# Splitting the first chunk of a CIN kernel in two and building both by TensorE selection

### What is the reference?

```python
e = stack([tbl_f[ids[:, f]] for f in range(39)], axis=1)     # (2048, 39, 16)
def _cin_layer(x0, xk, W, b):
    out = einsum('bhd,bmd,shm->bsd', xk, x0, W) + b[None, :, None]
    return relu(out)
x1 = _cin_layer(e, e, W1, b1)      # W1 (128, 39, 39)
x2 = _cin_layer(e, x1, W2, b2)     # W2 (128, 128, 39)
z = concatenate([x1.sum(-1), x2.sum(-1)], -1)
h = relu(concatenate([z, dense_ctx], 1) @ W_top1 + b_top1)   # 272 -> 512
h = relu(h @ W_top2 + b_top2)                                # 512 -> 256
y = h @ W_top3                                               # 256 -> 1
```

### Which lines change?

Chunk 0 (16 rows) becomes chunks 0 and 1 of 8 rows each, so there are eleven chunks and the tiles are the same. Both get their copies from TensorE (`select`): chunk 0 before the first bank, chunk 1 behind bank 1. A selection now puts copies 0 to 2 in one bank, from which ScalarE takes them in one copy, and copies 3 and 4 in another. Six wide banks of tiles 0 to 2 are computed earlier in the order of banks; the 24 banks of those three periods stay the same in number. Three of the five pieces of W2's low part are now made behind VectorE's first bank, where two were. The passes ahead of the first selection go from 11 and 1 to 6. The loads of W2's last three pieces are issued after the gathers of chunk 0 (one) and chunk 1 (two).

```diff
...
-WHOLE = 5
+WHOLE = 6
 TR = P // D
-CHUNK_ROWS = [2 * TR] * 4 + [4 * TR] * 6
+NEAR = 2
+CHUNK_ROWS = [TR] * NEAR + [2 * TR] * 3 + [4 * TR] * 6
 ROWS_PER_CORE = sum(CHUNK_ROWS)
 NQ = len(CHUNK_ROWS)
 MAXC = max(CHUNK_ROWS) * D
 ROW0 = [sum(CHUNK_ROWS[:q]) for q in range(NQ)]
+X1_AT = [MAXC - TR * D] * NEAR + [0] * (NQ - NEAR)
...
-FIRST = 5
+FIRST = 6
...
+KEPT_BANK, OTHER_BANK = [0, RING - 1], [1, Z2]
...
+FIRST_PERIODS = ["CCCCWWW", "CWCWCWCWWW", "CWCWCWC"]
 PERIOD = "WCWWCWCWCW"
 LAST_PERIOD = [4, 6, 7, 5, 8, 9]
...
+wide = []
 for p in range(NT):
     SLOT0.append(len(SLOTS))
     chain = [(p, n) for n in CHAIN]
-    wide = [(p - 1, n) for n in WIDE] if p > 0 else []
-    for kind in PERIOD:
-        of = chain if kind == "C" else wide
-        if of:
-            SLOTS.append(of.pop(0))
+    wide += [(p, n) for n in wide_of(p)]
+    for kind in FIRST_PERIODS[p] if p < len(FIRST_PERIODS) else PERIOD:
+        SLOTS.append((chain if kind == "C" else wide).pop(0))
+    assert not chain
...
-NEXT_MULTIPLY_AT = [7] * KT
-NEXT_AT = [11] * KT
+SELECT_AT = 1
+NEXT_MULTIPLY_AT = [0, 11]
+NEXT_AT = [5, 16]
+NEXT_TURN_AT = [5, 15]
+NEXT_KEEP_AT = [5, 16]
+NEXT_RELU_AT = [5, 17]
+NEXT_SPLIT_AT = [3, 15]
...
-WARM = 11
-NEAR = 4
-LAST_LOW_AT = 1
+WARM = 6
+LOW_W2_AT = {0: 2, 1: 3, 3: 4}
...
-            sp.wait_ge(near, 16 * NEAR)
-            sp.wait_ge(gathered[0], 16 * (GATHERS[0] - NEAR))
-            for i in range(FIRST_LOADS, PIECES):
-                load_w2(i)
-            for q in range(1, NQ):
+            for q in range(NEAR):
+                sp.wait_ge(gathered[q], 16 * GATHERS[q])
+                for i in [FIRST_LOADS] if q == 0 else range(FIRST_LOADS + 1, PIECES):
+                    load_w2(i)
+            for q in range(NEAR, NQ):
...
-            def keep_tile(g):
-                act.wait_ge(picked, g + 1)
-                act.copy(fac[:, 0, g, 0:cols(0)], ps[0:KR, g, 0:cols(0)]).then_inc(kept, 1)
+            def keep_tiles(q):
+                act.wait_ge(picked, 2 * q + 1)
+                act.copy(fac[:, q, 0:KEPT, 0:cols(q)],
+                         ps[0:KR, KEPT_BANK[q], 0:KEPT * cols(q)].rearrange("p (g n) -> p g n", g=KEPT)).then_inc(kept, 1)
...
-            for i in range(EARLY_PIECES):
-                high_w2(i)
-            for g in range(KEPT):
-                keep_tile(g)
-            keep_x0(0)
-            high_w2(EARLY_PIECES)
+            high_w2(0)
+            keep_tiles(0)
+            high_w2(1)
             act.wait_ge(b1_in, 16)
             relu_x1(0)
-            for i in range(EARLY_PIECES + 1, PIECES):
-                high_w2(i)
-            load_groups(SHARED[0])
+            keep_x0(0)
+            high_w2(2)
+            high_w2(3)
+            keep_tiles(1)
+            high_w2(4)
             for s in range(NS):
                 t, n = SLOTS[s]
-                if s == SHARED_AT:
-                    load_groups(SHARED[1])
+                if s in SHARED_AT:
...
+            def multiply_near(q, e):
                 f, g = EDGES[e]
-                n = cols(0)
+                n = cols(q)
+                dve.wait_ge(kept, q + 1)
+                if e == 0:
+                    wait(dve, x1_sum, q)
                 if g < KEPT:
-                    dve.wait_ge(kept, g + 1)
-                    later = fac[:, 0, g, 0:n]
+                    later = fac[:, q, g, 0:n]
                 else:
-                    dve.wait_ge(kept, KEPT)
-                    dve.wait_ge(picked, g + 1)
-                    later = ps[0:KR, g, 0:n]
-                dve.tensor_tensor(pair[:, e, 0:n], later, fac[:, 0, f, 0:n], ALU.mult).then_inc(first_pair_set, 1)
+                    dve.wait_ge(picked, 2 * q + 2)
+                    later = ps[0:KR, OTHER_BANK[q], (g - KEPT) * n:(g - KEPT + 1) * n]
+                dve.tensor_tensor(pair[:, e, 0:n], later, fac[:, q, f, 0:n], ALU.mult).then_inc(first_pair_set, 1)
...
+            low_w2(0)
             for e in range(KT):
-                multiply_first(e)
-            low_w2(EARLY_PIECES)
+                multiply_near(0, e)
+            low_w2(1)
             split_x1(0)
             sum_x1(0)
-            for i in range(EARLY_PIECES + 1, PIECES - 1):
-                low_w2(i)
...
-                if k == LAST_LOW_AT:
-                    low_w2(PIECES - 1)
+                if k in LOW_W2_AT:
+                    low_w2(LOW_W2_AT[k])
                 if k == LOW_W1_AT:
                     low_w1()
                 for i, e in due("multiply", k):
-                    multiply(i, e)
+                    if i < NEAR:
+                        multiply_near(i, e)
+                    else:
+                        multiply(i, e)
...
+            def select(q):
+                pe.wait_ge(gathered[q], 16 * GATHERS[q])
+                if q > 0:
+                    pe.wait_ge(x0_set, q)
+                each = GATHERS[q] * D
+                for g in range(GROUPS):
+                    at, i = (KEPT_BANK[q], g) if g < KEPT else (OTHER_BANK[q], g - KEPT)
+                    for j in range(PER):
+                        n = min(each, cols(q) - j * each)
+                        dst = ps[0:KR, at, i * cols(q) + j * each:i * cols(q) + j * each + n]
+                        mm = pe.matmul(dst, pick[:, g, j, :], emb[:, GATHER0[q] * D:GATHER0[q] * D + n], start=True, stop=True)
+                    if g in (KEPT - 1, GROUPS - 1):
+                        mm.then_inc(picked, 1)
...
+                if s == KEPT_BANK[1]:
+                    pe.wait_ge(kept, NEAR)
...
-            pe.wait_ge(near, 16 * NEAR)
-            keep_warm(1, 4, X1)
             pe.wait_ge(pick_set, GROUPS)
-            pe.wait_ge(gathered[0], 16 * (GATHERS[0] - NEAR))
-            each = GATHERS[0] * D
-            for g in range(GROUPS):
-                for j in range(PER):
-                    mm = pe.matmul(ps[0:KR, g, j * each:(j + 1) * each], pick[:, g, j, :], emb[:, 0:each], start=True,
-                                   stop=True)
-                mm.then_inc(picked, 1)
-            turn_x0(0)
+            select(0)
             pe.wait_ge(w1_sum, 1)
             for e in order_of(0):
                 contract(0, e)
+            turn_x0(0)
             turns = 1
             for s in range(NS):
                 t, n = SLOTS[s]
@@ -954,6 +974,8 @@
                     pe.wait_ge(low_set, q + 1)
                 low_pass(s)
+                if s == SELECT_AT:
+                    select(1)
...
```

More of the change, by code:

```diff
@@ L110 @@
 PIECES = 5
-EARLY_PIECES = 2
 FIRST_LOADS = 2
@@ L186 @@
         for e in range(KT):
-            plan("multiply", NEXT_MULTIPLY_AT[e] if q == 0 else at((MULTIPLY_AT if q == 1 else AHEAD_MULTIPLY_AT)[e]), (q + 1, e))
+            plan("multiply", NEXT_MULTIPLY_AT[q] if q < 2 else at((MULTIPLY_AT if q == 2 else AHEAD_MULTIPLY_AT)[e]), (q + 1, e))
     else:
@@ L197 @@
         plan("low_pair_first", TILE0[q] + 2, (q + 1, HALVES[1]))
-    ats = NEXT_AT if q == 0 else [at(k) for k in (FIRST_AT if q + 1 < FIRST else SPLIT_AT if q + 1 == FIRST else SPREAD_AT)]
+    ats = [NEXT_AT[q]] * KT if q < 2 else [at(k) for k in (FIRST_AT if q + 1 < FIRST else SPLIT_AT if q + 1 == FIRST else SPREAD_AT)]
     for e, k in zip(order_of(q + 1), ats):
         plan("contract", k, (q + 1, e))
-    turn = at(TURN_X0_AT) if q > 0 else 10
+    turn = at(TURN_X0_AT) if q > 1 else NEXT_TURN_AT[q]
     plan("turn_x0", turn, q + 1)
-    plan("keep_x0", turn + 2, q + 1)
-    plan("relu_x1", ats[-1] + 1, q + 1)
-    plan("split_x1", ats[-1] + (1 if q + 1 < FIRST else 2), q + 1)
+    plan("keep_x0", turn + 2 if q > 1 else NEXT_KEEP_AT[q], q + 1)
+    plan("relu_x1", ats[-1] + 1 if q > 1 else NEXT_RELU_AT[q], q + 1)
+    plan("split_x1", ats[-1] + (1 if q + 1 < FIRST else 2) if q > 1 else NEXT_SPLIT_AT[q], q + 1)
 for t in range(NT):
@@ L212 @@
     plan("layer1_z1", at, m)
-SHARED, SHARED_GROUPS = [1, 2], [1, 3]
-SHARED_AT = 14
+SHARED, SHARED_GROUPS = [2, 3], [1, 3]
+SHARED_AT = {9: 2, 20: 3}
 EARLY_GATHERS = 12
@@ L295, in cin_kernel @@
         rows_set = sem("rows_set")
-        near = sem("near")
         gathered = [sem(f"gathered{q}") for q in range(NQ)]
@@ L362, in loads @@
         def loads(q):
-            return (q + 1) // 2
+            return q // 2
         def chunks_of_rows(n):
@@ L393, in shifted @@
         def shifted(q, g):
-            start = ((q - 1) * 2 * M + START[g]) * LONG
+            start = ((q - NEAR) * 2 * M + START[g]) * LONG
             return bass.AP(fields.tensor, start, [[LONG, M], [STEP[g] * LONG, PER], [1, cols(q)]])
@@ L429, in _ @@
                     third = emb[j * M:(j + 1) * M, GATHER0[q] * D:GATHER0[q + 1] * D]
-                    sp.dma_start(fields[q - 1, :, j * each:(j + 1) * each].rearrange("(c i) n -> i c n", c=2),
+                    sp.dma_start(fields[q - NEAR, :, j * each:(j + 1) * each].rearrange("(c i) n -> i c n", c=2),
                                  third.unsqueeze(1).broadcast_to([M, 2, each])).then_inc(fields_out[u], 16)
```

(73 more changed lines are left out.)

### What does the profiler show before the change?

One profiled execution on the slowest core, in us unless ns is written; L12 is line 12 of the kernel. 1 busy time (PEld: TensorE's weight loads), 2 busy tenths in 40 slices (PEclk: granted clock), 3 DMA queues, 4 the chain that ended last, 5 costly groups with the idle time before them and its releaser, 6 DMA issues.

```text
span 325.4 us, 5089 instructions; the slowest of 8 cores (321.4 to 325.4 us)
## 1 busy us (share of the span) xinstructions
PE 310.5 (95%) x1358; PEld 232.5 (71%) x1358; DVE 284.5 (87%) x756; ACT 239.4 (74%) x848; POOL 189.6 (58%) x204
## 2 busy tenths in 40 slices
PE   8968979998998999899999999999999999999997
PEld 3546657786666677677777778687777776788786
DVE  3449989999998988899889898999999988999992
ACT  1236467877667877797888787978797889888971
POOL 6836765567654988978858895878273531111110
PEclk9999999999999999999999999999999999999999
DMA  6453123115018302300150015000500000000000
GB/s 161 109 179 88 28 72 78 22 26 162 5 31 235 100 5 67 116 3 5 27 156 3 7 23 159 3 7 6 164 13 0 2 2 0 0 1 3 0 0 2
DMA packets 14588, 16.82 MB, mean 52 GB/s; under 512 B 4342, under 2 KB 9557, under 8 KB 14559
## 3 DMA queue, kind: packets, MB, share of 16 engines
q1 hardware_dynamic: 11159, 15.32, 16.1%
q0 software_dynamic: 2880, 0.69, 2.7%
q10 hardware_dynamic: 520, 0.48, 0.6%
HBM read 15.21 MB, written 1.26 MB: 51 GB/s over the span
## 4 chain that ended last, share of the span: by engine, by line
PE 71%; DVE 19%; issue 5%; ACT 3%; POOL 0%; DVEq 0%; another core or an unknown queue 0%; POOLq 0%; ACTq 0%
PE ps L911 18%; PE ps L918 16%; PE ps L912 16%; PE ps L843 10%; DVE lanes L721 9%; DVE lanes L733 7%; PE ps L924 4%; ACT ps L616 2%; PE ps L878 1%; DVE pair L646 1%; PE ps L855 1%; PE ps L869 1%; PE ps L838 1%; PE ps L825 1%; PE ps L840 1%
## 5 line engine op out<-in xcount | busy, mean ns | idle before, releaser
L616 ACT ACTIVATE ps<-ps,x 128x128 f32<-128x128 f32 x760 | 209.1, 364 | 56.6 <-PE ps L918 46.5
L911 PE MATMUL ps<-w2h,x1h 128*128 128x512 f32 (+1 forms) x320 | 146.0, 456 | 5.7 <-DVE lanes L733 3.2
L733 DVE TENSOR_TENSOR lanes<-ps,lanes 128x512 f32<-128x512 f32 x190 | 130.3, 686 | 12.6 <-ACT ps L616 7.9
L918 PE MATMUL ps<-w2h,x1l 128*128 128x512 f32 (+1 forms) x320 | 123.7, 388 | 0.8 <-DVE x1l L670 0.4
L912 PE MATMUL ps<-w2l,x1h 128*128 128x512 f32 (+1 forms) x320 | 123.6, 386 | 0.0
L458 POOL DMA_INDIRECT emb<-table,rows x90 | 94.0, 1045 | 32.5 <-issue 20.8
L721 DVE SCALAR_TENSOR_TENSOR lanes<-ps,x,lanes 128x128 f32<-128x128 f32 x360 | 101.5, 345 | 3.6 <-PE ps L918 2.6
L911 PEld LDWEIGHTS ps<-w2h,x1h 128*128 128x128 f32 x320 | 60.2, 188 | 32.0 <-DVE lanes L733 10.7
L912 PEld LDWEIGHTS ps<-w2l,x1h 128*128 128x128 f32 x320 | 60.4, 189 | 15.3 <-issue 7.7
L489 POOL TENSOR_TENSOR lanes<-lanes 128x256 f32<-128x256 f32 x31 | 23.3, 750 | 81.8 <-DVE lanes L733 81.4
L918 PEld LDWEIGHTS ps<-w2h,x1l 128*128 128x128 f32 x320 | 60.0, 188 | 13.9 <-DVE x1l L670 0.8
(11 more groups left out here) (58 smaller groups left out, 134.2 us busy)
## 6 DMA issues: line engine op xcount, KB each, us to landing
fac<-fields SPq DMA_DIRECT2D x30, 234.0 KB
w2f<-w SPq DMA_DIRECT2D x4, 512.0 KB
emb<-table,rows POOLq DMA_INDIRECT x90
fac<-fields SPq DMA_DIRECT2D x11, 117.0 KB
fields<-emb SPq DMA_DIRECT2D x18, 53.6 KB
wt1s<-wt SPq DMA_DIRECT2D x1, 768.0 KB, 6.7
wt2s<-wt SPq DMA_DIRECT2D x1, 512.0 KB, 6.9
fac<-fields ACTq DMA_DIRECT2D x4, 117.0 KB
```

Source lines behind the costliest of these rows:

```text
L616: act.activation(lane, lane, ACT.Copy, scale=x0[:, t, m:m + 1]).then_inc(scaled, 1)
L733: dve.tensor_tensor(own, bank(s), own, ALU.add).then_inc(added, 1)
L911: pe.matmul(dst, part_of_x1(x1h, t), w2h[:, w], start=True, stop=False)
L918: pe.matmul(dst, part_of_x1(x1l, t), w2h[:, w], start=False, stop=True).then_inc(bank_full, 1)
```

### How fast was the old version?

| | us |
|---|---|
| median of 3 runs (lowest to highest) | 328.89 (328.05 to 331.98) |
| the profiled execution | 327.23 |
| its span, slowest core (5) | 325.4 |
| spans of the 8 cores | 321.4 to 325.4 |
| busy in the span: TensorE / VectorE / ScalarE / GpSimd | 310.5 / 284.5 / 239.4 / 189.6 |
| share of the chain that ended last: TensorE / VectorE | 71% / 19% |
| granted TensorE clock, every core | 1.000 |

### What happened to the run time?

New time over old: 1.0308, so slower.

| | before | after |
|---|---|---|
| median, us (lowest to highest) | 328.6 (328.05 to 331.98, 4 runs) | 339.25 (338.27 to 340.71, 4 runs) |
| profiled execution, us | 327.23 | 339.58 |
| spans of the 8 cores, us | 321.4 to 325.4 | 327.2 to 337.4 |
| granted clock by core | 1.000 | 0.965 to 0.995 |

The ratio is 1.0308, 95% interval 1.024 to 1.0376: the change makes the kernel 3% slower, by about 10.6 us. Ratios leave out executions in which one half of the chip (cores 0 to 3, or 4 to 7) ended over 1% later than the other at a lower clock; in the runs of the split kernel with 11 warm passes that was nearly every execution, with cores 0 to 3 the late ones, so no ratio is given for them, their time is the median of all executions, and the two halves of the chip stand apart.

The account below looks back on a forecast made before the run. The change acts through the start, with VectorE then TensorE the limit behind it: 5.3 less 3.5 less 1, about 1 us, to 3 without the stall, perhaps 0.5 more from smoothing; about 2.4 us faster, 326.5 us, range 322.5 to 330.0.

Parts of the forecast that it names:

- What VectorE gains early should reach the end nearly whole: Behind the first bank: VectorE, later TensorE, is the limit, both following a ring of six banks, so early gains last.
- The start was to come 4 to 6.7 us earlier: Second layer's first pass, at 24.24 us before: 17.5 us if VectorE's 2.53 us issue stall goes, 20 us if it stays.
- the 17.5 to 20 us that were forecast: Estimated begin of the second layer's first pass: 17.5 us without VectorE's 2.53 us stall, 20 us with it.
- The work moved behind the first bank: On busy VectorE: a piece of W2's low part, seven products of chunk 1, one split and sum; 3.5 us.
- One more piece of W2's low part: VectorE behind the first bank: a third piece of W2's low part is made there, 1.2 us.
- The seven products: VectorE behind the first bank: chunk 1's seven products, half the old ones with their fixed cost, 1.7 us.
- The split and sum: VectorE behind the first bank: one more split and sum, 0.6 us.
- The wait for the second selection and its copy: VectorE behind the first bank waits 0 to 2 us for chunk 1's selection and copy; 1 us in the sum.
- The earlier wide banks: Wide banks moved ahead keep VectorE's sum of work and only smooth it, perhaps 0.5 us more gain.
- The sum itself: Net gain: 5.3 less 3.5 less 1, about 1 us, to 3 us if VectorE's stall goes; about 2.4 us faster overall.
- the case that the stall goes: VectorE's 2.53 us stall called issue disappears at the start: first pass at 17.5 us, net gain 3 us.
- The way to the other side: TensorE idles, first passes at half speed; second selection stalls VectorE behind ScalarE's copies waiting for W2: 5 us, 331.5 us; slower by over 2%: 0.04.

### Why was the prediction wrong?

The forecast was 326.5 us, 2.4 us faster; the kernel came out 10.6 us slower. The main cause: VectorE's stretch from its first chain operation to the end of its work on the 34th of 320 banks grew from 36.2 to 46.9 us (medians of the eight cores), while its first chain operation came only 0.8 us earlier (24.2 to 23.4 us), and everything behind that takes the same 262 us in both kernels. The stretch grew by 5.3 us of work, most of it moved there by the split, and by 5.6 us of waiting, most of it for banks of TensorE in the new order and for a load that was issued too late. On cores 4 to 7, at 11 warm passes (the other four stood still for some microseconds at the start, as told below), the split alone made the stretch 6.2 us longer, the new order on top of it 1.0 us, and issuing chunk 3's loads ahead of bank 20 instead of 17 another 3.4 us.

Each part of the change, run alone, was a loss in time too: the new order of banks 4.0 us (1.0123 of the time before), 6 warm passes instead of 11 2.6 us (1.0079), and the split of chunk 0 2.5 us on the four cores that ran it undisturbed and about 7.5 us in the kernel's time.

- **What VectorE gains early should reach the end nearly whole: right, with the sign turned.** The median remainder behind the 34th bank differs by 0.2 us between the kernels; TensorE is busy 75.14 of 76 us from 224 to 300 us, against 75.13.
- **The start was to come 4 to 6.7 us earlier: failed; it was 0.8 us.** Two errors. The baseline, a first bank at 24.24 us, was read from the slowest core of one execution, which alone had stood still for 2.5 us; the first bank of the other seven began at 20.98 to 22.33 us, and their first chain operations at 23.5 to 24.9 us against that one's 26.8. And the shorter start was priced at full clock. With 11 warm passes the first bank came at 18.2 to 19.4 us on the undisturbed cores, inside the 17.5 to 20 us that were forecast, and the first chain operation at 20.3 to 20.4 us, some 4 us earlier; with 6, the clock of 0.50 took 3 us of it back. The first selection took 3.2 us on every core with 11 passes, and 4.2 to 6.1 us on seven of the eight with 6.
- **The work moved behind the first bank, put at 3.5 us: too small, 5.3 us.** One more piece of W2's low part was reckoned where two came (1.2 us in the stretch before, 3.7 after). The seven products were put at 1.7 and took 1.6 us. The split and sum were put at 0.6 us, and 0.5 us came on the other products.
- **The wait for the second selection and its copy, put at 0 to 2 us: about right on most cores.** VectorE waited 1.0 us for it on the middle core, and 3.4 us on the slowest, where the selection ran at half clock. But it was the only wait in the sum. VectorE's idle time in the stretch went from 1.4 to 7.0 us on the middle core: 2.0 us went to a load that wasn't looked at (ScalarE issues chunk 3's copies ahead of bank 20, and VectorE wants them behind its eighteenth bank), and 2.7 us to banks of TensorE, which VectorE didn't wait for before. With the loads ahead of bank 17 the kernel's time fell by 3.7 us, and the spans of the undisturbed cores by 3.1.
- **The earlier wide banks were only to smooth VectorE's work, for perhaps 0.5 us more: wrong in sign, and the step that left out the waits on TensorE's banks.** VectorE's operations are the same, but the order alone, on the kernel before, made the stretch 3.5 to 4 us longer: wide banks need ScalarE first, and they ran into its work for the next chunk and its two DMA issues (1.6 us), until TensorE stood 2.85 us for a product behind them; later VectorE waited 2.5 us for TensorE's banks. A sum of busy time can't price an order; the waits at the point where three engines' plans meet must be looked at.
- **The sum itself.** 6.7 us off the start less 3.5 less 1 is 2.2 us, not 3, for the case that the stall goes; the 3 needs a wait of nothing. The forecast of 2.4 us was a little too high by its own terms.
- **The way to the other side, half the warm passes and a stall at the second selection, 5 us: real, but held for unlikely, and only a part of the loss.** TensorE idled 1.3 to 3.7 us ahead of the selection on the eight cores, and all eight ran some of the stretch from 11.7 to 34 us at 0.50 (3.4 to 20.4 us of it); in all four executions every core's mean clock was below 1.00. It follows from the kernel's own schedule: six passes end at 8.6 to 9.9 us, and the gathers let the selection start at 11.2 to 12.7 us. By the Trainium skill, page "TensorE: Matmul & The Clock Gate", section "Part 1: The HAM clock gate", the clock has two states, 1.2 and 2.4 GHz, chosen by how busy TensorE has been recently; the trace agrees with the two states, 0.50 in the windows behind the idle stretch and 1.00 before it, but one core stayed at 0.50 for 20.4 us with TensorE busy nearly all the time. Putting the passes back gave the undisturbed cores 3.2 us and left the slowest core's time at 339.87 us. The stall's supposed reason, ScalarE's copies waiting for W2, did not show on the two cores looked at: ScalarE had been idle for 3.3 and 4.6 us when it made the copy, and the second selection had only begun 2.4 and 3.6 us before.

What stays open: why engines of cores 0 to 3 stand still in the first 22 us with the selection done, in each trace of the split with 11 passes on two or more of them, and cores 4 to 7 never. Most often it is ahead of VectorE's fourth product, for 1.7 to 4.8 us; on one core it was ahead of the first. Of before's eight cores only core 5 showed it. Holding W2's last loads until the first copy was made (issue at 15.1 us) didn't end it: core 0 still waited 3.4 us, while they landed. It is the difference between the 2.5 us that the split costs on the undisturbed cores and the 7.5 us in the kernel's time, which follows the slowest core.

### What carries over to other kernels?

Read the start from all cores before a saving is taken off it: the slowest core of one execution can carry a stall of its own, and the slowest core's first bank stood 2 to 3 us behind the others' here, and a part of the forecast gain was that difference. Splitting the first piece of work to start earlier pays only if what it moves behind the start doesn't land on the engine that is the limit there; here 4 us earlier were bought with 6.2 us on VectorE. And warm passes are sized by when the data land, not by how much work follows them: with too few, TensorE idled up to 3.7 us and the first work ran at half clock; with too many, data that had landed waited for the passes to end. Last, when the order of work changes, look again at every load whose place was chosen for the old order: one load three banks too late cost 3.4 us.

### What did the runs show of the hardware?

- The same number of warm passes gives different clocks on different cores of one execution: with 6 passes on the kernel before, two cores stayed at 1.00 through the start, two were at 0.50 for 3.4 us, and four for 10 to 14 us; those four made their first chain operation at 28.5 to 29.4 us, the first two at 22.7 and 22.8.
- No idle gap is needed ahead of the selection for the clock to fall: in the split kernel with 11 passes and earlier loads, core 5's TensorE was busy for 11.98 of the 12 us from 8 to 20 us, and its clock was 0.50 from 17.3 to 24.1 us.
- The half clock can last while TensorE is busy: it stayed at 0.50 for 20.4 us on one core though TensorE was busy 8.87 and 10.00 of 10 us in that time; other cores with the same program left it after 3.4 to 10.3 us.
- Halving the rows didn't shorten a selection: at full clock 30 passes of 48 columns took 3.17 us and 30 of 96 columns 3.22 us. So the split added a whole selection to TensorE's work.
- Two loads issued by ScalarE in the midst of its work cost it 0.81 to 0.83 us each.
